# One gathered turn for every up unit, gathers without a pace, and the sums of a round moved ahead of the hidden matmuls

### Which function is being tuned?

```python
def reference(...):
    h = x @ Win.T + bin
    for l in range(4):
        y = silu(layernorm(h) * ln1_w + ln1_b)
        y = sconv(y, phazor, last_conv)         # a scan over the 2048 tokens
        h = h + y * sc_lin
        y = silu((layernorm(h) * ln2_w + ln2_b) @ W1.T + b1)
        h = h + y @ W2.T + b2
    x = _layernorm(x + layernorm(h) @ Wout.T + bout)
    Wg, Wu, Wd = (codebook[idx].reshape(idx.shape[0], -1) for idx in (idx_gate, idx_up, idx_down))
    u = silu(x @ Wg.T) * (x @ Wu.T)             # 1376 inner rows, 64 indices of 8 values each
    return _layernorm(x + u @ Wd.T)             # idx_down is 512 x 172
```

### Which lines change?

All ten up units of the full tiles are now `POOLED`. What is gathered is no longer a part of each round but the whole turn 0, so a pooled unit has three rounds of four quads. There are 312 quads (before 324), 78 rounds (before 88), and 848 gathers (before 800). Of the quads 32 instead of 40 lie ahead of the feed-forward loop: the attention loop takes 24 instead of 32, alternately two and one to an item. Each phase has 28.

`turn_up`, which adds the gathered turn, runs ahead of the last round's sums: 16 matmuls of 8 output rows, spread over all four column groups (before: 4 matmuls of 32 output rows in one column group). The paces of GpSimd are gone (`BURSTS`, `in_step`). A tile's down gathers wait only for their buffer, an up gather for its buffer, of which there are two. Where the up gathers stand among the blocks of down gathers is the table `UP_AFTER`. The indices of the up gathers are copied by VectorE from indices that lie there already (`keep_up`), in place of 7 DMAs. Those of down are loaded for four tiles, and SP's queue loads a further tile's at seven places (`refill`). In the feed-forward loop `add_up(quad - 2)` stands directly behind the candidates.

```diff
-    POOLED = {2 * k + 1: ahead for k, ahead in zip(
-        range(3, FULL), ((3, 0), (5, 3), (6, 2), (7, 1), (8, 0), (8, 3), (9, 2)))}
+    POOLED = sorted([2 * k + 1 for k in range(FULL)] + [2 * k for k in BOTH])
+    UP_AFTER = (0, 0, 8, 14, 18, 21, 25, 28, 32, 35)
...
+    UPS = 2
+    LEAD = 4
+    IRING = RING + 1
...
-    AHEAD_QUADS = EARLY + 2 * ITEMS
+    AHEAD_QUADS = sum(unit < 2 for unit, _, _ in ORDER) + LEAD
...
-        return range(EARLY + 2 * t, EARLY + 2 * t + 2)
+        slots = AHEAD_QUADS - EARLY
+        return range(EARLY + -(-t * slots // ITEMS), EARLY + -(-(t + 1) * slots // ITEMS))
...
+            def refill(k):
+                columns = JD if k < FULL else REST // CS
+                done = k - IRING
+                sp.wait_ge(s[f"down_in{done % RING}"], 16 * KT * JD * (done // RING + 1))
+                sp.wait_ge(s["index_down_in"], 16 * done + 16)
+                place = k % IRING * JD
+                sp.dma_start(idx_down[:, :, place:place + columns], idn[:, :, k * JD:k * JD + columns]).then_inc(s["index_down_in"], 16)
...
             def gather_up(n):
-                if n == 0:
-                    pool.wait_ge(s["index_up_in"], 16 * len(POOLED))
-                else:
-                    pool.wait_ge(s["summed"], ROUNDS * (list(POOLED)[n - 1] + 1))
+                pool.wait_ge(s["index_up_kept"], 2 if POOLED[n] >= 2 else 1)
+                if n >= UPS:
+                    pool.wait_ge(s["summed"], rounds_through(POOLED[n - UPS]))
                 for j in range(JD):
-                    if n:
-                        in_step()
-                    elif j and j in BURSTS:
-                        pool.wait_ge(s["up_in"], 16 * j)
...
             def gather_down(k, q):
+                if q == 0:
+                    pool.wait_ge(s["index_down_in"], 16 * (1 + max(0, k - IRING + 1)))
                     if k >= RING:
-                        in_step()
-                    elif j in BURSTS and begun + j:
-                        pool.wait_ge(s[f"down_in{k}"], 16 * (begun + j))
-                    column = k * JD + j
+                        pool.wait_ge(s["turned_down"], k - RING + 1)
...
-                for part in range(parts_n):
-                    done = mm(sums[part * SUB:(part + 1) * SUB, 0:nw], adder[:, SUB - CS - CS * n:2 * SUB - CS - CS * n],
-                              chosen[(quad + 1 - parts_n + part) % CHOSEN][:, 0:nw], n == 0, n == ROUNDS - 1)
+                for part in range(PARTS):
+                    done = mm(sums[part * SUB:(part + 1) * SUB, 0:nw], adder[:, SUB - CS - CS * turn:2 * SUB - CS - CS * turn],
+                              chosen[(quad + 1 - PARTS + part) % CHOSEN][:, 0:nw], first, turn == TURNS - 1)
...
                 for q in range(KT):
-                    mm(bank[3 + unit % 2][P - SUB:P, q * P:(q + 1) * P], stage_up[:, q * SUB:(q + 1) * SUB], ident[:, :])
+                    for part in range(PARTS):
+                        column = (PARTS * q + part) * CS
+                        mm(bank[3 + unit % 2][part * SUB:part * SUB + CS, q * P:(q + 1) * P], stage_up[n % UPS][:, column:column + CS], ident[:, :],
+                           False, False)
...
                         candidates(quads[slot])
+                        if quads[slot] > AHEAD_QUADS:
+                            add_up(quads[slot] - 2)
...
-                    if slot < len(quads):
-                        if quads[slot] > AHEAD_QUADS:
-                            add_up(quads[slot] - 2)
...
+                v.tensor_copy(idx_up[:, k0:k1, :], columns[:, :, :, 0]).then_inc(s["index_up_kept"], 1)
```

More of the change, by code:

```diff
@@ L140, in round_of, with rounds_through @@
     def round_of(quad):
-        unit, n, _ = ORDER[quad]
-        return ROUNDS * unit + n
+        return quad // PARTS
+    def rounds_through(unit):
+        return sum(len(turns_of(u)) for u in range(unit + 1))
     def ends_round(quad):
-        unit, n, part = ORDER[quad]
-        return part == parts_in(unit) - 1
+        return quad % PARTS == PARTS - 1
     def ends_unit(quad):
-        return 0 <= quad and ends_round(quad) and ORDER[quad][1] == ROUNDS - 1
-    def sums_at(quad):
-        return ends_round(quad - 2)
+        return 0 <= quad and ends_round(quad) and ORDER[quad][1] == TURNS - 1
     def rows_in(unit):
@@ L301, in spread_parts @@
             def spread_parts(quad):
-                unit, turn_n, part = ORDER[quad]
-                n, slot = unit // 2, unit % 2 * UNIT + ROUNDS * part + turn_n
+                unit, turn, part = ORDER[quad]
+                n, slot = unit // 2, unit % 2 * UNIT + TURNS * part + turn
                 nw = width(quad)
@@ L355, in _ @@
             for quad in range(EARLY, ALL_QUADS):
+                for k in range(IRING, TILES):
+                    if quad == quads_of(k - IRING)[REFILL]:
+                        refill(k)
                 spread_parts(quad)
@@ L428, in gather_down @@
+                for j in range(JD if k < FULL else REST // CS):
+                    column = k % IRING * JD + j
                     pool.indirect_dma_start(stage_down[k % RING][:, q, j * CS:(j + 1) * CS], None, a["L0_ffn_codebook"],
@@ L917, in _ @@
             for t in range(ITEMS):
-                quad, second = quads_in(t)
+                quads = quads_in(t)
                 if t % NC:
@@ L931, in _ @@
                     back(t - 3)
-                candidates(quad)
+                candidates(quads[0])
                 if t >= 2:
                     spread(t - 2)
-                candidates(second)
-                add_up(quad - 1)
-                add_up(second - 1)
+                for quad in quads[1:]:
+                    candidates(quad)
+                for quad in quads:
+                    add_up(quad - 1)
             def turn_down(k, n):
@@ L1301, in _ @@
                     add_mixed(t - 1)
-                one_hots(quad + 1)
+                one_hots(quads[0] + 1)
                 v.wait_ge(s["rs1_made"], t + 1)
@@ L1326, in _ @@
                 tt(d, g, tab[:, l, :], ALU.mult).then_inc(s["damped"], 1)
-                choose(quad)
-                one_hots(second + 1)
-                choose(second)
+                choose(quads[0])
+                for quad in quads[1:]:
+                    one_hots(quad + 1)
+                    choose(quad)
             for b in range(2):
```

112 lines of the change are left out of this document (42 added, 70 removed).

### Where does the old version spend its time?

The page is one execution under the profiler, slowest core; times in us unless marked ns, Lnnn a source line. Parts: engine busy times, 40 slices in busy tenths (PEclk is TensorE's granted clock), DMA queues, the critical chain, the costliest instruction groups (busy, mean ns, idle before and its releaser), DMA issues.

```text
span 1301.5 us, 16670 instructions
## 1 busy us (share of the span) xinstructions
PE 1241.4 (95%) x5467; PEld 864.9 (66%) x5467; DVE 1052.6 (81%) x2290; ACT 262.4 (20%) x395; POOL 850.0 (65%) x815
## 2 busy tenths in 40 slices
PE   6868999979999999999999999999999999999998
PEld 4534444436777777777777777776777776778876
DVE  3998999868988778878778878777878777879845
ACT  2325676674000000000000000000000000000025
POOL 3566656666677777777766777566777666777700
PEclk8978999989999999999999999999999999999999
DMA  9322222201334323343323433323333323334303
GB/s 216 55 68 52 59 51 52 51 3 36 97 94 93 68 69 87 90 92 83 71 59 84 92 87 83 73 61 76 92 89 84 71 60 78 90 76 87 67 1 130
DMA packets 97291, 98.54 MB, mean 76 GB/s; under 512 B 50797, under 2 KB 55669, under 8 KB 97206
## 3 DMA queue, kind: packets, MB, share of 16 engines
q1 hardware_dynamic: 67572, 89.16, 23.6%
q0 software_dynamic: 25600, 3.33, 7.7%
q10 hardware_dynamic: 4034, 4.98, 1.3%
HBM read 92.50 MB, written 4.90 MB: 75 GB/s over the span
## 4 chain that ended last, share of the span: by engine, by line
PE 87%; DVE 8%; issue 2%; ACT 1%; SPq 1%; DMA 1%; DVEq 0%; ACTq 0%
PE cand L684 46%; PE bank L684 40%; DVE one_hot L1076 3%; DVE work L1060 1%; DMA book_in<-in_L_ffn_codebook 1%; DVE small L1060 1%; DVE chosen L1094 1%; PE cand L860 1%; SPq L325 0%; ACT x L537 0%; PE bank L951 0%; DVE x L1060 0%; DVE tab L1060 0%; ACT x1t_hi L541 0%; DVE work L1321 0%
## 5 line engine op out<-in xcount | busy, mean ns | idle before, releaser
L428 POOL DMA_INDIRECT stage_down<-in_L_ffn_codebook,idx_down x688 | 726.9, 1057 | 335.9 <-issue 185.3
L684 PE MATMUL cand<-one_hot,book 128*128 128x512 f32 (+1 forms) x2592 | 665.7, 399 | 17.1 <-DVE one_hot L1076 17.1
L1076 DVE TENSOR_SCALAR one_hot<-bc,low_of 128x512 fp32r<-128x512 uint16 (+1 forms) x1296 | 545.3, 482 | 116.7 <-PE cand L684 114.6
L684 PEld LDWEIGHTS cand<-one_hot,book 128*128 128x128 f32 x2592 | 477.8, 189 | 206.4 <-issue 61.8
L1094 DVE SCALAR_TENSOR_TENSOR chosen<-bc,high_of,cand 128x512 f32<-128x512 uint16 (+1 forms) x324 | 235.1, 726 | 10.8 <-PE bank L684 7.5
L684 PE MATMUL bank<-x1t_hi,w 128*128 128x512 f32 (+1 forms) x704 | 242.0, 399 | 0.0
L415 POOL DMA_INDIRECT stage_up<-in_L_ffn_codebook,idx_up x112 | 121.0, 1080 | 51.0 <-issue 30.4
L684 PEld LDWEIGHTS bank<-x1t_hi,w 128*128 128x128 f32 (+1 forms) x704 | 130.2, 185 | 33.2 <-issue 2.1
L684 PE MATMUL bank<-x1t_lo,w 128*128 128x512 f32 (+1 forms) x352 | 138.8, 394 | 0.0
L630 ACT ACTIVATE prod<-bank 128x512 f32<-128x512 f32 (+1 forms) x44 | 26.3, 598 | 390.7 <-PE bank L684 390.7
L637 ACT ACTIVATE act_hi<-prod 128x512 fp32r<-128x512 f32 x40 | 25.3, 632 | 335.4 <-DVE prod L1060 335.4
(11 more groups left out here) (179 smaller groups left out, 755.6 us busy)
## 6 DMA issues: line engine op xcount, KB each, us to landing
bc<-index_parts SPq DMA_DIRECT2D x292, 256.0 KB, 3.2
stage_down<-in_L_ffn_codebook,idx_down POOLq DMA_INDIRECT x688, 2.8
bc<-index_parts_rest SPq DMA_DIRECT2D x32, 192.0 KB, 3.2
x<-in_L_attn_x ACTq DMA_DIRECT2D x4, 1024.0 KB, 10.8
out_x<-x SPq DMA_DIRECT2D x16, 256.0 KB, 2.0
stage_up<-in_L_ffn_codebook,idx_up POOLq DMA_INDIRECT x112
index_parts<-parts_t SPq DMA_DIRECT2D x20, 32.0 KB, 1.9
w_in<-in_L_attn_W ACTq DMA_DIRECT2D x2, 256.0 KB, 8.4
```

The source lines that it names most:

```text
L428: pool.indirect_dma_start(stage_down[k % RING][:, q, j * CS:(j + 1) * CS], None, a["L0_ffn_codebook"], bass.IndirectOffsetOnAxis(ap=idx_do ...
L684: return pe.matmul(dst, lhs, rhs, start=start, stop=stop)
L1076: done = v.tensor_scalar(one_hot[quad % 2][:, q, 0:nw], bc[quad % BCS][:, 0:nw], low_of[:, q:q + 1], None, ALU.is_equal)
```

### How fast was the old version?

| | |
|---|---|
| time, median of 3 runs | 1305.3 us (1304.39 to 1306.11) |
| time of the profiled execution | 1303.51 us |
| its span from first to last instruction | 1301.5 us |
| mean granted TensorE clock | 0.981 |
| TensorE busy | 1241.4 us (95%) |
| VectorE busy | 1052.6 us (81%) |
| GpSimd busy | 850.0 us (65%) |
| ScalarE busy | 262.4 us (20%) |

### What was predicted before the run?

TensorE was taken to bound the feed-forward loop, TensorE and VectorE together the attention loop. Terms -17.3 + 0.95 - 9 + 0.4 = -25 us gave 1278.5 profiled, 1280 on the median; own range 1273 to 1286, 8 in 10 within 1268 to 1296.

### What happened to the run time?

New time over old: 0.9835, so faster.

The change took **1284.8 us** (median of four runs, 1281.12 to 1285.78), the kernel before 1305.7 in the same series: a ratio of 0.9835, 95% interval 0.9812 to 0.9857. The profiled execution of the change is the fastest of its four: 1281.12 us, span 1279.4, mean granted clock 0.980, so against the profiled execution of before the gain is 22.4, and 22.1 in the span.

A forecast was written before the change was run, and what follows sets the result against it.

The forecast's parts named there:

- The attention loop, eight quads less: Attention loop: eight pairs of items fall from 20.56 to 18.4 us each, gaining 17.3 us; bounds 9.4 and 19.3.
- I add 0.5 for that: 18.4: Attention loop: 0.5 us added to a pair's 17.9 for VectorE's work behind a two-quad item reaching into the next.
- the prediction's own sign: Attention loop: the prediction is wrong if an item of one quad is no shorter than one of two.
- The rival at 1288: Attention loop gives less: one-quad item 9.1, two-quad 10.28, gain 9.4 in place of 17.3, 1288 us; chance 14%.
- The feed-forward loop: Four quads and eight rounds less, gathered turns repriced: sum 10.7 us, discounted to 9, bounds 4 and 11.
- The turn-up: Gathered turn of an up unit: four column groups run at once, 0.95 us a unit, nine in the feed-forward loop.
- The rival "in line": Gathered turns: 32 instructions run in line, 3.5 us a turn, 25 us in ten units, 1305 us, no change; 8%.
- The sums ahead of the hidden matmuls: Feed-forward loop: moving the sums changes nothing; each needed choice is made a whole quad, 1.86 us, ahead.
- GpSimd: 48 gathers more without pace: 1.375 us each at the end, last issued at 1190, ready 27 us before needed.
- The rival in which GpSimd becomes the bound: End of kernel: a pitch 3% above measured makes the tail wait; 1285 to 1302 (6%) or slower (4%); 10% together.
- The setup: Setup: two copies on VectorE cost 0.4 us, with 0.83 us as upper bound; DMAs leaving SP's queue give nothing.
- The clock in the attention loop: Attention loop: TensorE about 89% busy, lower clock for some 20 us loses about 10 us, 1290; chance 4%.

The follow-up runs named there:

- Experiment 5: The changed kernel with VectorE making the second choice of a two-quad item only after copying the next item's state: 1282.47 us, ratio 0.9818.
- experiment 2: The changed kernel with a round's sums put back to the end of the slot, behind the hidden and down matmuls: 1281.56 us, ratio 0.982.
- Experiment 3: The changed kernel with 40 instead of 32 quads ahead of the feed-forward loop, two in every attention item: 1281.07 us, ratio 0.9826.
- experiment 6: The changed kernel with the 16 matmuls of a gathered turn issued one column group after the other: 1292.68 us, ratio 0.99.
- experiment 8: The kernel before the change with only GpSimd's paces of the feed-forward loop taken away, setup orders and bursts kept: 1304.9 us, ratio 0.9997.
- experiments 3 and 4: The changed kernel with 40 quads ahead of the feed-forward loop, 1281.07 us; the changed kernel with one-quad and two-quad attention items exchanged, 1288.48 us.
- the last one: The changed kernel with 40 quads ahead, sums at the slot's end and second choices behind the next item's state copy: 1276.4 us, ratio 0.978.

### Why was the prediction right, point by point?

**The attention loop, eight quads less: right in kind, one term too small.** "I add 0.5 for that: 18.4" is the step that failed: the pair took 19.0, so the 0.5 came out at 1.1 beyond the 17.9 of the two items. The item of two quads was nearly right (9.45 for 9.4; 9.05 without a round's sums and 10.3 with them, for 8.9 and 10.0). For the other one the prediction took the chain from mixed to the value, 8.5, which only the two undelayed items ahead of a layer's beginning reached (8.5 and 8.4). One takes 8.9 by the wait for ScalarE, which the prediction did not see, and four 9.8 or more by VectorE's lag. Over twelve items 3.7 us of the forecast's gain did not come, and the prediction's own sign, an item of one quad no shorter than one of two, did. The rival at 1288 named what the trace shows, a wait of the state's copy that splits the variances, and had its size wrong, 9.1 and 10.28 for a pair. Experiment 5 showed that the wait is little of the cause: without the split the items of 9.8 were hardly shorter, as VectorE is still at work on what the item of two quads left. That a round's sums fall mostly into items of two quads had a small part in it: exchanged, the twelve items took 0.7 us less.

**The feed-forward loop: the sum was nearly right, the discount was not.** 10.7 us were added up, and 9 taken, since "where VectorE sets the pace a round less on TensorE gives nothing". 11.3 came. Even the smaller turn-up is in it: nine at 0.87 in place of 0.95 are 0.7 us, which makes the sum 11.4. But the sums' new place cost 1.0 (experiment 2), so what quads, rounds and turns gave was 12.3, above the prediction's bound of 11. Experiment 3 shows for the quads that there was nothing to discount: eight quads fewer in this loop gave 2.06 us each, and 1.86 with a quarter of a round's 1.08 is 2.13. For the rounds no run shows it.

**The turn-up: right.** The four groups ran at once, 0.87 us for 0.95. The rival "in line" could be made by hand (experiment 6): 1.78 to the sums, not 3.5, because even then the loads overlap in part. The 32 loads of 90 ns take 2.09 us together there, and 0.77 in the trace of the change. The Trainium skill, TensorEngine Tiling (Array Packing), section Restrictions, says that column tiling disables the fast weight load; by these rows the loads are none the less hidden behind one another, and the time is set by whether neighbouring matmuls use different groups.

**The sums ahead of the hidden matmuls: right in size, wrong in detail.** The prediction has the choice that a sum needs made "a whole quad (1.86 us) ahead of the place where it is wanted", and its profile has sums that wait for no choice. That did not hold: TensorE waits 14.7 us for choices, in 36 places. The waits of VectorE for sums (7.5 before, 17.3 in experiment 2) and 18 us of waiting for one-hots went in exchange. The net is 1 us lost, in two pairs of kernels (926.1 and 925.1; 909.6 and 908.5).

**GpSimd: right.** Pitch 1.36 for 1.375 behind the attention loop, last gather issued at 1178 for 1190, margin from the issue 44 us for 30. The rival in which GpSimd becomes the bound was tested by 48 gathers: with 6% more of them the kernel is back where it was before. A margin of 45 us is 5% of the pitch over the last 646 gathers, where the prediction gave 3% as the point, and the wait falls on tile 8 before it falls on the last, which the prediction left out. The paces of the feed-forward loop had been worth nothing (experiment 8); those of the setup were not taken away by themselves.

**The setup: small and somewhat larger than said.** The two copies take 0.17 and 0.40 us where 0.4 was said for both. The rest of the 1.8 us is not settled: with the setup of the change the first `mixed` came between 95.8 and 98.4 us in the kernels above, and with that of the kernel before at 94.2 and 98.3 (experiment 8), with different stretches at the lower clock. So these traces show no loss by the change. The 1.6 us gained behind the attention loop is of this kind too (56.0 us, and 54.2 in the change repeated).

**The clock in the attention loop: the rival did not come.** It was granted at 1.00 in 108:240 with TensorE busy 92%, and 0.54 just ahead of it, in 102:108, where it was 0.66 before.

### What carries over to other kernels?

Where two engines are both full and work is taken from alternate items, price the item with less work by its own chain. To this chain belong the wait for a bank that the next item now wants to overwrite sooner, and what an engine still owes from the item before. The matmuls of 8 output rows here took half the time when consecutive ones went to different column groups (0.87 and 1.78 us). Background work belongs in the stage where it costs least per unit (1.6 us a quad in the attention loop at full clock, 2.06 in the feed-forward loop). Compare stages where the granted clock is the same. And when a move only renames a wait, look for the engine behind it.

### What did the runs show of the hardware?

TensorE's granted clock falls to the lower of its two levels in stretches of the setup, of the first items of the attention loop and behind that loop. TensorE often waits there (in the change it was busy 29.2 of 48 us in 60:108 and 50.1 of 58 in 240:298), and how many such stretches there are differs between executions of the same kernel. The four runs of the change had spans of 1279.4, 1284.0, 1283.1 and 1283.0 us at mean clocks of 0.980, 0.974, 0.976 and 0.977; the fastest of its repetitions had 1276.4 and 0.984. So 1% of mean clock goes with some 8 us here. In the windows behind the attention loop it was 0.88 for the change, 0.94 for the change repeated, 0.82 in experiments 3 and 4 and 0.83 in the last one, and the stage took 56.0, 54.2, 62.5, 63.0 and 60.8 us. What decides between them was not tried.

With 17.35 us without work ahead of tile 8's turning, the four matmuls that follow took 0.42 us each where others took 0.27: they ran at the lower level (granted 0.50 in 1097.5:1100).
